# Turning the q and k rows of three attention jobs by transposing DMA, with parts of the maxima on GpSimd and biases on ScalarE

**Trace summary.** How to read it: one execution, slowest core, us unless ns; L and a number is a source line. 1 busy time by engine, 2 the same in 40 slices (tenths; PEclk the granted TensorE clock), 3 DMA queues, 4 the chain that set the end, 5 groups by cost and what they waited for, 6 DMA issues and landing times.

```text
span 200.5 us, 3957 instructions; the slowest of 8 cores (195.9 to 200.5 us)
## 1 busy us (share of the span) xinstructions
PE 176.7 (88%) x1504; PEld 110.5 (55%) x1504; DVE 149.1 (74%) x389; ACT 105.0 (52%) x194; POOL 37.8 (19%) x53
## 2 busy tenths in 40 slices
PE   7964997899968899999699999999987879979993
PEld 2322354333544477876367787763634334768882
DVE  4246589998999955997759899575799985776433
ACT  2052165478982657561679225238881789247400
POOL 8183027002917200000151000000000410030000
PEclk9998599999999999999999999999999999999999
DMA  5899996160001961000000000000000000000002
GB/s 135 167 302 285 287 357 151 15 153 6 3 0 16 353 190 75 3 0 0 0 3 0 3 0 0 3 2 2 0 3 0 2 3 0 0 3 0 2 29 78
DMA packets 8883, 13.19 MB, mean 66 GB/s; under 512 B 2580, under 2 KB 6168, under 8 KB 8864
## 3 DMA queue, kind: packets, MB, share of 16 engines
q1 hardware_dynamic: 8440, 12.90, 22.5%
q10 hardware_dynamic: 424, 0.04, 0.3%
HBM read 12.40 MB, written 0.53 MB: 65 GB/s over the span
## 4 chain that ended last, share of the span: by engine, by line
issue 33%; PE 28%; DVE 23%; DMA 4%; SPq 4%; ACT 3%; POOL 3%; POOLq 0%; ACTq 0%; DVEq 0%
DVE neg_max L809 8%; DMA rope_s<-in_t 4%; SPq L345 4%; PE pV L1014 3%; PE pS L949 3%; PE pX L925 2%; POOL xb L470 2%; PE pS L1043 2%; DVE swapped L821 2%; PE pS L916 1%; DVE x L719 1%; PE pS L987 1%; PE pX L1002 1%; PE pS L953 1%; PE pS L1047 1%
## 5 line engine op out<-in xcount | busy, mean ns | idle before, releaser
L556 ACT ACTIVATE probs<-pX 128x512 f32<-128x512 f32 x64 | 35.6, 596 | 10.3 <-PE pX L1002 9.9
L809 DVE TENSOR_REDUCE neg_max<-pS 128x2 f32<-128x512 f32 x44 | 29.3, 683 | 1.3 <-PE pT L987 0.6
L1043 PE MATMUL pF<-h_f,w_fc 128*128 128x256 f16 x160 | 24.0, 273 | 0.0
L1002 PE MATMUL pX<-qT,kT 64*128 64x256 f16 x128 | 19.1, 274 | 1.6 <-ACT probs L556 1.2
L869 PE MATMUL pV<-idle 128*128 128x512 f16 x57 | 17.8, 431 | 1.1 <-DVE idle L578 1.1
L987 PE MATMUL pS<-kT,qT 64*128 64x256 f16 x88 | 15.4, 272 | 2.4 <-ACT qT L550 1.5
L443 POOL TENSOR_TENSOR rs_a<-rs_a,minus_half 128x2 f32<-128x2 f32 x5 | 4.0, 800 | 67.7 <-DVE rs_a L672 58.7
L1014 PE MATMUL pV<-probs,v_ones 128*32 128x256 f32 x256 | 16.7, 384 | 0.0
L1043 PEld LDWEIGHTS pF<-h_f,w_fc 128*128 128x128 f16 x160 | 15.7, 98 | 1.8
L434 POOL TENSOR_TENSOR w_fc<-stage_fc,w_fc 128x256 f16<-128x256 f32 x16 | 11.1, 726 | 23.1 <-ACT w_fc L489 23.1
L1047 PE MATMUL pF<-h_f,w_fc 128*128 128x256 f16 x80 | 15.4, 273 | 0.0
(11 more groups left out here) (190 smaller groups left out, 375.9 us busy)
## 6 DMA issues: line engine op xcount, KB each, us to landing
stage_fc<-in_fc SPq DMA_DIRECT2D x6, 512.0 KB, 15.3
stage_qkv<-in_qkv SPq DMA_DIRECT2D x4, 384.0 KB, 7.6
hidden<-in_ada SPq DMA_DIRECT2D x1, 1536.0 KB, 13.4
...
stage_fc<-in_fo SPq DMA_DIRECT2D x2, 512.0 KB, 7.9
gate<-gates_dram SPq DMA_DIRECT2D x2, 512.0 KB, 4.3
probs<-in_t SPq DMA_DIRECT2D x1, 512.0 KB, 3.7
...
```

Source lines behind the costliest of these rows:

```text
L556: act.activation(probs[:, n % PRING].rearrange("p k t -> p (k t)"), pX[n % 2][:, :], ACT.Exp, scale=SCALE).then_inc(sem("b_exp"), 1)
L809: dve.tensor_reduce(neg_max[:, t, 2 * p + e:2 * p + e + 3:2], tiles(use_bank(("score", n))[:, :]), AX.X, ALU.max, negate=True).then_inc(se ...
L1002: ins = pe.matmul(pX[n % 2][:, k * TOK:(k + 1) * TOK], kT[s][rows, n // 2, k * P:(k + 1) * P], qT[s][rows, n // 2], start=True, stop=True)
L1043: pe.matmul(dst, w[:, e, k, rows], x16[:, 0, k], start=False, stop=False)
```

**Timings so far.**

| what | before |
|---|---|
| median of 3 runs (lowest, highest) | 200.9 us (200.27, 202.13) |
| profiled execution, its own time | 202.29 us |
| its span on the slowest core (all cores: 195.9 to 200.5) | 200.5 us |
| PE busy over the span | 176.7 us (88%) |
| DVE busy | 149.1 us (74%) |
| ACT busy | 105.0 us (52%) |
| POOL busy | 37.8 us (19%) |
| DMA, q1: share of 16 engines | 22.5% |
| chain that ended last | issue 33%, PE 28%, DVE 23%, DMA 4%, SPq 4%, ACT 3%, POOL 3% |
| PE busy in 20:40, 100:120, 120:140, 180:200.5 us | 17.96, 19.67, 19.33, 17.32 us |
| DVE busy in 40:60 and 100:120 us | 18.70, 16.55 us |
| ACT busy in 180:200.5 us | 6.55 us |
| mean DMA share in 100:180 us | 0.01 |
| granted TensorE clock in 0:20, 20:40, 40:180 us | 0.97, 0.86, 1.00 of full |

**Reference program.**

```python
# layer 0, shifts and scales from a small network on cond
h = _rmsnorm(x, g1) * (1.0 + scale1[:, None, :]) + shift1[:, None, :]
x = x + _mha(h, ...)                      # rope on q and k, softmax over 256 keys
h = _rmsnorm(x, g2) * (1.0 + scale2[:, None, :]) + shift2[:, None, :]
a, gate = jnp.split(h @ w_fc + b_fc, 2, axis=-1)
x = x + (a * _silu(gate)) @ w_fo + b_fo
# layer 1, shifts, scales and gates from silu(cond) @ ada_w.T + ada_b
h = _modulate(_layernorm(x), shift_msa, scale_msa)
x = x + gate_msa[:, None, :] * _attention(h, padding_mask, ...)   # masked softmax
h = _modulate(_layernorm(x), shift_mlp, scale_mlp)
h = jax.nn.gelu(h @ fc1_w.T + fc1_b, approximate=True) @ fc2_w.T + fc2_b
x = x + gate_mlp[:, None, :] * h
```

**Change tried.**

- The rows of q and k lie in one tile `rows`, and their turned form in one tile for each sequence. For jobs 1, 2 and 3 the first four turn steps and their keeps are gone; SyncE issues one `dma_start_transpose` for each tile of 128 tokens (128 x 2048 float16) when its rows are complete. Job 0 stays on TensorE.
- The two parts of the maximum are made by GpSimd in three small instructions for each group (before: two on VectorE).
- Layer 1's feed-forward biases are added by ScalarE in the gelu, which goes from 2 instructions of 512 columns to 4 of 256 for each step; layer 0's first half gets its bias in VectorE's product. The bias matmuls of these are gone.
- Layer 1's first feed-forward has a third PSUM bank; the last projection runs half by half; the rstd chain is two dependent steps long, not three.
- All five lists are in new orders; the PE list holds 37 warm matmuls, 57 before.

```diff
+DMA_JOBS = (1, 2, 3)
...
-        q_rows, k_rows = (sb(n, [P, TT, HEADS, ROWS], F16) for n in ("q_rows", "k_rows"))
-        qT = [sb(f"qT{s}", [P, PAIRS, TOK], F16) for s in range(SEQS)]
-        kT = [sb(f"kT{s}", [P, PAIRS, TOK], F16) for s in range(SEQS)]
+        rows = sb("rows", [P, TT, 2 * HEADS, ROWS], F16)
+        k_rows, q_rows = rows[:, :, 0:HEADS], rows[:, :, HEADS:2 * HEADS]
+        turned_rows = [sb(f"turned{s}", [P, 2 * PAIRS, TOK], F16) for s in range(SEQS)]
+        kT = [turned_rows[s][:, 0:PAIRS] for s in range(SEQS)]
+        qT = [turned_rows[s][:, PAIRS:2 * PAIRS] for s in range(SEQS)]
...
+        def fc_out(stream, layer, n):
+            return (pF + [pT, pF[0]])[n] if stream == "f" and layer else fc_bank[stream][n % 2]
...
+            def turn_by_dma(job):
+                s = job % SEQS
+                for t in range(TT):
+                    sp.wait_ge(sem("a_rows"), 4 * job + 2 * (t + 1))
+                    if t == 0:
+                        after(sp, "b_done", TT * (job - 1))
+                    sp.dma_start_transpose(turned_rows[s][:, :, t * P:(t + 1) * P],
+                                           rows[:, t].rearrange("p h c -> p (h c)")).then_inc(sem(f"a_qkT{t}"), 16)
...
+            turn_by_dma(1)
             sp.wait_ge(sem("w_fc0_lo"), 4)
...
+            turn_by_dma(2)
+            turn_by_dma(3)
...
+                elif kind == "slots":
+                    heads = slice(4 * n, 4 * n + 4)
+                    m = neg_max[:, :, heads].unsqueeze(3)
+                    hi, lo = (q_rows[:, :, heads, MAX_SLOT + e:MAX_SLOT + e + 1] for e in range(2))
+                    pool.wait_ge(sem("a_max"), 16 * job + 4 * (n + 1))
+                    after(pool, "a_max_slots", HEADS // 4 * (job - 1) + n + 1)
+                    own.add(pool.tensor_scalar(hi, m, 1 / MAX_UNIT, None, ALU.mult))
+                    own.link(pool.tensor_scalar(unit_max[:, n].unsqueeze(3), m, 1 / MAX_UNIT, None, ALU.mult))
+                    pool.tensor_tensor(lo, unit_max[:, n].unsqueeze(3), hi, ALU.subtract).then_inc(sem("a_max_slots"), 1)
...
-                    act.activation(wide[stream][:, n % 2], src, ACT.Gelu_apprx_tanh).then_inc(sem(f"{stream}_gelu"), 1)
-                    act.activation(hi, src, ACT.Gelu_apprx_tanh).then_inc(sem(f"{stream}_gelu"), 1)
+                    for j in range(2):
+                        src = fc_out(stream, layer, n)[:, j * TOK:(j + 1) * TOK]
+                        b = b_col[:, FC1_B + 2 * n + j:FC1_B + 2 * n + j + 1]
+                        act.activation(wide[stream][:, n % 2, j * TOK:(j + 1) * TOK], src, ACT.Gelu_apprx_tanh, bias=b).then_inc(
+                            sem(f"{stream}_gelu"), 1)
+                        act.activation(parts16[stream][0][:, 2 * n + j], src, ACT.Gelu_apprx_tanh, bias=b).then_inc(
+                            sem(f"{stream}_gelu"), 1)
...
-                elif kind == "slots":
-                    heads = slice(4 * n, 4 * n + 4)
-                    m = neg_max[:, :, heads].unsqueeze(3)
-                    hi, lo = (q_rows[:, :, heads, MAX_SLOT + e:MAX_SLOT + e + 1] for e in range(2))
-                    dve.wait_ge(sem("a_max"), 16 * job + 4 * (n + 1))
-                    own.link(dve.tensor_scalar(hi, m, 1 / MAX_UNIT, None, ALU.mult))
-                    dve.scalar_tensor_tensor(out=lo, in0=m, scalar=1 / MAX_UNIT, in1=hi, op0=ALU.mult,
-                                             op1=ALU.subtract).then_inc(sem("a_max_slots"), 1)
...
+                    if job in DMA_JOBS:
+                        if n == 1:
+                            pe.wait_ge(sem("a_v"), job + 1)
+                        if n == 0:
+                            for t in range(TT):
+                                pe.wait_ge(sem(f"a_qkT{t}"), 16 * (by_dma(job) + 1))
...
-                        unit = sel[:, NFC[0] * layer + m:NFC[0] * layer + m + 1].to_broadcast([P, TOK])
-                        pe.matmul(dst, fc_bias[:], unit, start=True, stop=False)
+                        by_pass = not layer and j
+                        if by_pass:
+                            unit = sel[:, NFC[0] * layer + m:NFC[0] * layer + m + 1].to_broadcast([P, TOK])
+                            pe.matmul(dst, fc_bias[:], unit, start=True, stop=False)
```

More of the change, by code:

```diff
@@ L73 @@
[L73 to L102, removed]
+        c00.t1.0 c00.warm.0 c00.warm.0 c00.line.0 c00.warm.0 c00.warm.0 c00.warm.0 c00.warm.0 c00.warm.0
@@ new lines @@
+        c00.t2.0 c00.warm.0 c00.warm.0 c00.warm.0 c00.line.1 c00.warm.0 a00.turn_x.0 c00.warm.0 c00.warm.0
+        c00.t2.1 c00.fcb.0 a00.qkv.0 a00.qkv.1 a00.qkv.2 c00.warm.0 c00.warm.0 a00.qkv.3 c00.ada.0
+        c00.warm.0 a00.turn.0 c00.line.2 c00.warm.0 a00.turn.1 a00.turn.2 a00.turn.3 c00.warm.0 a00.score.0
+        a00.score.1 c00.warm.0 c00.warm.0 a00.score.2 c00.warm.0 a00.score.3 a00.score.4 c00.warm.0
+        a00.score.5 c00.warm.0 a00.score.6 a00.turn.4 a00.score.7 c00.warm.0 a00.score.8 b00.st.0
@@ new lines @@
+        a00.score.9 b00.st.1 a00.turn.5 a00.score.10 b00.st.2 b00.st.3 a00.score.11 a00.score.12
+        a00.score.13 b00.st.4 c00.warm.0 c00.warm.0 a00.score.14 b00.st.5 b00.st.6 a00.score.15 b00.st.7
+        a00.turn.6 c00.line.3 a00.turn.7 c00.warm.0 b00.st.8 a01.turn_x.0 b00.values.0 b00.st.9 a01.qkv.0
+        b00.st.10 b00.st.11 a01.qkv.1 a01.qkv.2 a01.qkv.3 b00.st.12 b00.st.13 b00.values.1 b00.st.14
+        b00.st.15 b00.values.2 b00.values.3 a01.score.0 a01.score.1 a01.score.2 b00.proj.0 a01.score.3
@@ new lines @@
+        b00.proj.1 a01.score.4 a01.score.5 a01.turn.4 a01.score.6 c00.warm.1 a01.score.7 c00.warm.1 b01.st.0
+        b01.st.1 a01.score.8 f00.turn_x.0 c00.warm.1 a01.score.9 c00.warm.1 c00.warm.1 c00.warm.1 c00.warm.1
+        b01.st.2 c00.warm.1 a01.score.10 b01.st.3 f00.fc.0 a01.turn.5 f00.fc.1 f00.fc.2 b01.st.4
+        a01.score.11 a01.score.12 b01.st.5 f00.fc.3 f00.fc.4 a01.score.13 b01.st.6 b01.st.7 b01.values.0
+        a01.turn.6 f00.fc.5 f00.fc.6 b01.st.8 b01.st.9 f00.fc.7 a01.score.14 a01.score.15 b01.st.10
@@ new lines @@
+        b01.st.11 f00.fo.0 f00.fo.1 f00.fo.2 f00.fo.3 a01.turn.7 b01.values.1 b01.st.12 b01.st.13 b01.st.14
+        b01.st.15 b01.values.2 b01.values.3 a10.turn_x.0 b01.proj.0 b01.proj.1 a10.qkv.0 a10.qkv.1
+        f01.turn_x.0 a10.qkv.2 a10.qkv.3 f01.fc.0 f01.fc.1 a10.score.0 a10.score.1 a10.score.2 f01.fc.2
+        f01.fc.3 a10.score.3 a10.score.4 a10.score.5 f01.fc.4 a10.turn.4 f01.fc.5 b10.st.0 b10.st.1
+        a10.score.6 a10.score.7 a10.score.8 f01.fc.6 f01.fc.7 a10.turn.5 a10.score.9 a10.score.10 f01.fo.0
@@ new lines @@
+        a10.score.11 a10.score.12 a10.score.13 f01.fo.1 a10.score.14 a10.score.15 f01.fo.2 f01.fo.3
+        a10.turn.6 c00.warm.2 b10.st.2 b10.st.3 b10.st.4 a10.turn.7 b10.values.0 a11.turn_x.0 b10.st.5
+        b10.st.6 a11.qkv.0 a11.qkv.1 b10.st.7 a11.qkv.2 b10.st.8 a11.qkv.3 b10.st.9 b10.st.10 b10.st.11
+        b10.values.1 b10.st.12 b10.st.13 b10.st.14 a11.score.0 a11.score.1 b10.st.15 a11.score.2
+        b10.values.2 a11.score.3 a11.score.4 b10.values.3 a11.score.5 a11.score.6 a11.score.7 a11.turn.4
@@ new lines @@
+        b10.proj.0 b10.proj.1 a11.score.8 a11.turn.5 a11.score.9 b11.st.0 b11.st.1 a11.score.10 b11.st.2
+        a11.score.11 a11.score.12 b11.st.3 c00.warm.3 b11.st.4 a11.score.13 b11.st.5 a11.score.14 a11.turn.6
+        a11.score.15 b11.st.6 b11.st.7 b11.values.0 b11.st.8 b11.st.9 a11.turn.7 b11.st.10 b11.st.11
+        b11.values.1 b11.st.12 b11.st.13 f10.turn_x.0 b11.st.14 b11.st.15 b11.values.2 b11.values.3
+        b11.proj.0 b11.proj.1 f10.fc.0 f10.fc.1 f10.fc.2 g11.turn_x.0 f10.fc.3 g11.fc.0 g11.fc.1 g11.fc.2
@@ L103 @@
+        g11.fo.0 f10.fo.0 g11.fc.3 g11.fo.1 f10.fo.1 f10.fo.2 f10.fo.3 g11.fo.2 g11.fo.3
     """,
     "DVE": """
[L105 to L113, removed]
@@ L119 @@
[L119 to L128, removed]
@@ L129 @@
[L129 to L133, removed]
+        c00.line.0 c00.t1b.0 c00.t1act.0 c00.fcb.0 c00.line.1 a00.stats.0 c00.mods0.0 a00.rstd.0 a00.norm.0
@@ new lines @@
+        a00.norm.1 a00.h.0 w00.qkv.1 a00.lo.0 c00.fcb.1 a00.h.1 c00.line.2 a00.lo.1 c00.silu.0 a01.stats.0
+        a00.cos.0 a00.qkr.0 a00.cos.1 a00.qkr.1 a00.rows.0 a00.rows.1 a01.rstd.0 a00.keep.1 a01.norm.0
+        a00.keep.3 c00.mods0.1 a00.smax.0 a00.smax.1 a00.smax.2 a00.smax.3 a00.smax.4 a00.smax.5 a00.smax.6
+        a00.smax.7 a00.smax.8 a00.smax.9 a00.smax.10 a00.smax.11 a00.smax.12 a00.smax.13 a00.smax.14
+        a00.smax.15 c00.line.3 a01.norm.1 c00.mods1.0 a01.h.0 a01.h.1 a01.lo.0 a01.lo.1 c00.gates.0
@@ new lines @@
+        a01.cos.0 a01.qkr.0 a01.cos.1 a01.qkr.1 a01.rows.0 b00.swap.0 a01.rows.1 b00.on.0 b00.swap.1
+        b00.on.1 a01.smax.0 a01.smax.1 b00.res.0 a01.smax.2 a01.smax.3 b00.res.1 a01.smax.4 f00.stats.0
+        a01.smax.5 f00.rstd.0 f00.norm.0 f00.norm.1 a01.smax.6 a01.smax.7 f00.h.0 a01.smax.8 f00.h.1
+        f00.lo.0 f00.lo.1 a01.smax.9 a01.smax.10 f00.silu.0 f00.hid.0 f00.silu.1 f00.hid.1 f00.silu.2
```

(104 more changed lines are left out.)

82 lines of the change are left out of this document (41 added, 41 removed).

**Forecast.** The prediction took TensorE to hold most of the span, with VectorE fuller about 40:60 and its maxima the chain in job 0. Credits of 10.5 us less 5.0 charged gave 5.5 off 200.9: 195.4 us, range 189.5 to 202.

**After the run.** Run time went up by 7.2%.

The change made the kernel slower. The median of 5 runs is 216.0 us (214.2 to 217.2), against 200.9 us of the kernel before on the same chip (5 runs, 200.3 to 203.0). The ratio is 1.072, with a 95% interval of 1.066 to 1.078.

The account below looks back on a forecast made before the run.

Parts of the forecast that it names:

- The time on offer: Whole kernel: turns credited 5.5 us, biases 2.5, job 0's slots 1.6, other VectorE relief and shorter last projection 0.9; together 10.5.
- 7.4 us of turn steps: TensorE, jobs 1 to 3: twelve turn steps at 0.62 us go, 7.4 us, of which 5.5 credited.
- 3.5 us of bias matmuls: TensorE: 32 bias matmuls at 0.11 us go, 3.5 us, of which 2.5 credited.
- 6.4 us of VectorE's work: VectorE: sixteen pairs of maximum slots at 0.2 us go, 6.4 us in all, as the forecast has it.
- the 5.0 charged: Costs taken off the credit: 4.5 us for jobs 1 to 3's transfers, 0.5 us for GpSimd's longer way to the last slots.
- I charge 1.5 us per job: Ahead of first scores of jobs 1 to 3: two transposing transfers in a row cost 1.5 us per job, 4.5 in all.
- about 5 us from first turn to first score before: Jobs 1 to 3, kernel before: about 5 us, set against two transfers of an estimated 4 to 6 us each.
- The rival: Jobs 1 to 3: transfers take 10 us each, scores wait some 5 us more, about 206 us; slower by over 1%: 0.17.
- the 1.6 us credited to job 0: VectorE, job 0: its four slot pairs on the chain between maxima go, worth 1.6 us.
- ScalarE's doubled gelus don't bind: Last 20.5 us: ScalarE was busy only 6.55 us, so no cost was charged for doubled gelus.
- 1.8 us by the forecast: Closing feed-forward, chain TensorE alone: removed bias matmuls there save some 1.8 us, counted in full.

**Why the prediction was wrong.**

The main cause of the measured outcome is the wait for the turned rows. Each of a job's two 512 KB transfers lands about 5.5 us after its issue, and TensorE, with nothing left in its list to do, stands still for 9 to 11 us in three waits on every core; its clock then falls to half behind them. With the transfers alone put into the kernel before, it took 214.3 us, a ratio of 1.074, as much as the whole change (1.072). With the waits removed from the changed kernel and the transfers kept, it took 204.9 us beside 201.3 of the kernel before, about 11 us less than with them. The other 4 us are a loss of the new lists, in which some cores fall to half clock without any wait for a transfer. With the turns put back on TensorE in the new lists the kernel took 213.4 us, so undoing the transfers alone doesn't mend it.

- **The time on offer did not come on the slowest core.** The forecast took 7.4 us of turn steps, 3.5 us of bias matmuls and 6.4 us of VectorE's work off, and credited 10.5 us. With no wait for a transfer the changed kernel's best core ran 193.1 us, against 195.6 us for the best core of before on that chip: 2.5 us. Its median core was level with before (197.0 and 197.2 us) and its slowest core slower. This is the larger part of the miss of 20.6 us: about 14 us of it stand with the waits removed, and about 6 us are what the waits and the clock behind them cost (11 us) beyond the 5.0 charged. One reason, argued and not tested, is that TensorE's busy time is not a sum of removable pieces, for the maxima on VectorE and the chain of copies and exponents stand in the same stretches.
- **The step on the transfers that failed: "I charge 1.5 us per job".** Beside the same lists without the waits, the intervals between the jobs' first scores were 4.9, 5.0 and 4.1 us longer, waits and half clock together. The duration of a transfer was estimated well, 4 to 6 us against 5.5 measured. The charge set two in a row against "about 5 us from first turn to first score before", and counted on other work to fill the rest. From first issue to first score it was 8.6 us. The right measure is from complete rows to first score, since both transfers can't be done before the rows are: 2.6 us before, 7.3 us after, 4.7 us more in job 1. The list held about 2.5 us of other work behind the complete rows, then TensorE stood for 4.8 us.
- **The clock was left out altogether.** The forecast had no term for it. A filled wait shows its price: with 46 idle matmuls ahead of the three first scores, job 1's first score coming as late as ever (30.4 us after job 0's), the ratio fell from 1.072 to 1.043, some 5.9 us, and the clocks of the cores, in the profiled executions, went from between 0.93 and 0.97 to between 0.97 and 1.00. The page of before had hinted at the risk: its TensorE list held 57 warm matmuls. The new list holds 55 (not 37, as the description of the change says), so it isn't their number that failed; none of them stands ahead of the three first scores, where TensorE now waits. The Trainium skill, "TensorE: Matmul & The Clock Gate", section "HAM oscillation — how this bites in real kernels", has the missing term: beside the waits for transfers it counts a penalty for the throttled stretches that follow them. The clock of 0.50 right behind the 4.8 us wait agrees.
- **The rival was right in its way and wrong in its condition.** The forecast's way to the other side was "10 us each" for a transfer, giving 206 us. Its sum doesn't come out either, since 5 us for each of three jobs on top of 195.4 is 210. No transfer needed to be slow: at 5.5 us each the kernel came to 216. Nor was transposing the trouble, as plain transfers of the same bytes in 256-byte pieces landed in 5.7 us (median) and left the kernel at a ratio of 1.072. The Trainium skill, "DMA: Bandwidth & Descriptors", section "Latency and other measured facts", gives an effective 261 GB/s for transposing transfers with a non-contiguous middle dimension, by which 512 KB would be an estimated 2.0 us of moving. From issue to landing it took 5.5 us here, so by that figure alone the wait would have looked small, and the measurement decides.
- **GpSimd's slots: of the 1.6 us credited to job 0, 0.5 came.** Job 0's maxima took 10.4 us from the first to the last, where they had taken 10.9 (medians of the cores). A pair of slots is ready 0.89 us after its first instruction starts, instead of 0.42 on VectorE, so it comes later to those who wait for it. Where GpSimd's list has a pair queue behind the splitting of weights, the move costs more than it brings: with all but the transfers and the new orders, the slots put into GpSimd's old list by hand, job 0's maxima took 13.2 us and the kernel 205.7 us, a ratio of 1.021. The longer way from job 0's first score to job 1's in the changed kernel (30.4 us for 27.4) is not theirs, as it was 25.5 us with the waits for the transfers removed.
- **"ScalarE's doubled gelus don't bind" was wrong too, by the chain of the profile.** The closing feed-forward lost its bias matmuls, worth 1.8 us by the forecast. From its normalised rows to the product that lets the last residual step start it took 18.7 us after (190.11 to 208.80) and 18.9 us before (177.76 to 196.67). The chain of the changed kernel shows part of the reason: ScalarE's gelus, four for each step and 0.35 to 0.38 us apart, now stand in it for 1.2 us, where the chain before was TensorE alone from 178.31 us on. No run took the gelus back by themselves.

```profile
194.92 0.47 ACT probs L621
195.38 0.37 ACT probs L619
195.75 0.37 ACT probs L621
196.12 0.05 issue
196.17 0.61 PE pS L1114 x4
```

An average of 6.55 us busy in 20.5 said nothing of that: the gelus come in a bunch, and the next product waits for the last of them.

What stays open: which step of the new lists costs the 4 us between "no waits" and the kernel before. In the medians it lies between the first scores of jobs 1 and 2 (53.3 us for 50.6). Single cores fall to half clock at about 36, 58 to 65 or 152 us there, and only the two that don't, at 193.1 and 194.6 us, are below the best core of before. It isn't the number of warm matmuls. Undoing the transfers in the new lists gave 213.4 us with clocks of 0.93 to 0.98, which says that these lists lose clock when the turns return, but not through which step.
